# Edge aggregation of a graph layer: per-edge-block matmuls with accumulating DMAs, and edges sorted into cells with sums in PSUM

**Profile.** The page is one execution under the profiler, slowest core; times in us unless marked ns, Lnnn a source line. Parts: engine busy times, 40 slices in busy tenths (PEclk is TensorE's granted clock), DMA queues, the critical chain, the costliest instruction groups (busy, mean ns, idle before and its releaser), DMA issues. The chain is left out here.

```text
span 4465.7 us, 70709 instructions
## 1 busy us (share of the span) xinstructions
PE 3127.9 (70%) x16198; PEld 2548.6 (57%) x16198; DVE 2518.6 (56%) x10585; ACT 1267.2 (28%) x3231; POOL 3236.2 (72%) x2189
## 2 busy tenths in 40 slices
PE   1067666667666766666766666767656767999998
PEld 0055555555555555555555555555545557999997
DVE  2754444444444444444444444444448977777776
ACT  1122222222222222222222222222224542222222
POOL 0488888888888888888888888888874553555555
PEclk9588888887888888888888888888877768999999
DMA  9967676767676677767666666666669863343431
GB/s 387 344 88 89 87 89 85 89 88 89 86 89 87 85 89 88 89 85 89 88 82 79 79 78 80 79 79 78 78 85 313 278 213 118 115 128 106 144 105 62
DMA packets 480939, 523.73 MB, mean 117 GB/s; under 512 B 50078, under 2 KB 456937, under 8 KB 477268
## 3 DMA queue, kind: packets, MB, share of 16 engines
q0 software_dynamic: 262080, 255.26, 47.3%
q1 hardware_dynamic: 214740, 228.28, 16.1%
q10 hardware_dynamic: 4032, 39.06, 2.1%
HBM read 171.48 MB, written 371.73 MB: 122 GB/s over the span
## 5 line engine op out<-in xcount | busy, mean ns | idle before, releaser
L583 POOL DMA_INDIRECT acc_dram<-big x1664 | 2605.9, 1566 | 519.9 <-issue 369.2
L942 PE MATMUL ps<-big 128*128 128x128 f32 x3328 | 869.0, 381 | 961.1 <-DVE big L1226 945.3
L942 PEld LDWEIGHTS ps<-big 128*128 128x128 f32 x3328 | 608.8, 232 | 1292.2 <-DVE big L1226 950.5
L956 PE MATMUL ps<-big 128*128 128x256 f32 x3328 | 1062.8, 475 | 0.3 <-DMA big<-xs_dram 0.3
L1239 DVE TENSOR_TENSOR big<-big,acc_dump 128x4 int32<-128x4 f32 x416 | 68.0, 163 | 1484.4 <-DMA acc_dram<-big 1484.3
L785 ACT COPY big<-ps 128x512 f32<-128x512 f32 x832 | 486.9, 585 | 1352.2 <-PE ps L956 780.8
L956 PEld LDWEIGHTS ps<-big 128*128 128x128 f32 x3328 | 796.8, 253 | 127.0 <-DMA big<-xs_dram 0.5
L1224 DVE TENSOR_SCALAR big<-ps,big 128x128 f32<-128x128 f32 x1664 | 677.1, 407 | 77.4 <-issue 49.0
L779 ACT COPY big<-ps 128x256 f32<-128x256 f32 x832 | 309.5, 372 | 878.6 <-PE ps L942 878.5
L1226 DVE TENSOR_SCALAR big<-iota_f,big 128x128 f32<-128x128 f32 x1664 | 509.6, 306 | 0.0
L1229 DVE SCALAR_TENSOR_TENSOR big<-ps,big,earlier 128x128 f32<-128x128 f32 x1664 | 483.2, 350 | 0.0
(11 more groups left out here) (171 smaller groups left out, 3626.4 us busy)
## 6 DMA issues: line engine op xcount, KB each, us to landing
big<-acc_dram SPq DMA_DIRECT2D x98, 512.0 KB, 6.9
acc_dram<-big ACTq DMA_DIRECT2D x27, 1408.0 KB, 36.6
big<-xs_dram SPq DMA_DIRECT2D x208, 128.0 KB, 2.3
acc_dram<-big POOLq DMA_INDIRECT x1664, 3.8
big<-in_x_dram SPq DMA_DIRECT2D x28, 768.0 KB, 6.7
buf_dram<-big SPq DMA_DIRECT2D x69, 258.0 KB
big<-buf_dram SPq DMA_DIRECT2D x33, 516.0 KB
big<-in_L_ffn_w_dram SPq DMA_DIRECT2D x16, 1024.0 KB, 8.3
```

What stands on the lines that cost most here:

```text
L583: pool.indirect_dma_start(out=acc_flat, out_offset=bass.IndirectOffsetOnAxis(ap=idx_a[:, par, c:c + 1], axis=0), in_=rows[:, par, c, :], i ...
L942: mm = pe.matmul(bank(2 + c // 2, (c % 2) * P, (c % 2 + 1) * P), is_node[:, par, c, :], same_w[:, par, c, :], start=True, stop=True)
L956: mm = pe.matmul(bank(4 + 2 * par + c // 2, (c % 2) * D, (c % 2 + 1) * D), g_sb[:, par, c, :], window[:, g // 2, :], start=True, stop=True)
```

**Old kernel.**

| | us |
|---|---|
| median of 3 runs | 4467.04 |
| the profiled execution, its span | 4465.7 |
| PE busy | 3127.9 (70%) |
| PE weight loads busy | 2548.6 (57%) |
| DVE busy | 2518.6 (56%) |
| ACT busy | 1267.2 (28%) |
| POOL busy | 3236.2 (72%) |

**Task.**

```python
# 12500 nodes of 256 floats, 212500 edges (100000 random pairs both ways, and one loop per node),
# sorted by dst. GNN step, then a mixture-of-experts FFN that the change does not touch.
gathered = edge_val[:, None] * x[edge_col]               # edge_col = dst, x = layernorm(nodes)
e1 = jax.ops.segment_sum(gathered, edge_row, num_segments=12500)   # edge_row = src
e2 = e1 * (learnable_diag + 1.0)
out = (x - e2) @ weight + bias
```

**Modification.** Edges are sorted on the chip into cells. A group is 13 columns (1664 edges, one dst window of 128 nodes, 128 groups); a panel is 256 src nodes (49 panels); a cell (group, panel) has 32 slots. The stages are:

1. LayerNorm also stores each scaled row as three bf16 parts (high, middle, low) in xp_dram.
2. Ranking: for each of the 128 groups, one-hots of the panels (13 x 49), 20 bf16 matmuls with triangular and all-ones matrices, two ScalarE copies, a GpSimd product and a VectorE sum give each edge's rank in its cell. Edges over rank 32 are ranked again and go to 9 overflow columns of 32 slots per group.
3. Routing: for each group, one-hots of the cell column (13 x 58) and of the slot (13 x 32) on VectorE, two products with the edge's packed indices and weight on GpSimd, and 13 fp32 matmuls place them into cells. The rows are turned and stored (rel_dram, spill_dram).
4. Cells, in two halves of 64 groups with the windows resident in SBUF: for each of 2 x 49 panels, 8 steps m of two sets of 4 groups, 784 steps in all. A step has 24 bf16 matmuls with 32-column one-hots (the 4 groups of a set write 32 output partitions each, 3 parts are summed), a scale by the edge weight into high (ScalarE) and low (VectorE) fp32r parts, two 256-wide one-hots of the src node (VectorE), and 8 fp32r matmuls that add in PSUM over all 8 steps of the panel. The panel is then stored once into accumulator copy 2 or 3.
5. Overflow columns, 288 in all, interleaved with stage 4, go through a merge of equal nodes and accumulating indirect DMAs into copies 0 and 1.

If a window is too narrow or a group overflows beyond 288 slots, the general path of before is taken. Node stage and experts are unchanged.

```diff
@@ -34,7 +34,11 @@
 EPS = 1e-5
 COPIES = 4
 GC = 4
-BC = 8
+GCH = 13
+QG = 4
+PW = 256
+CAP = 32
+KOV = 9
...
+                def slots_load(h, n, k, after):
+                    if after is not None:
+                        sp.wait_ge(got, after)
+                    sp.dma_start(slot_oh[:, k, :, :].rearrange("p q n -> p (q n)"),
+                                 rel_dram[bass.ds(n, 1), h * HQ * P:(h + 1) * HQ * P].to_broadcast([P, HQ * P])).then_inc(slot_in[k], 16)
...
+            def select_rank(t, r):
+                pool.wait_ge(rank_copied, t + 1)
+                pool.tensor_tensor(rank_b[:, r, :, :], rank_b[:, r, :, :], in_pan[:, r, :, :], ALU.mult).then_inc(rank_sel, 1)
...
+                def slot_values(t):
+                    par = t % 2
+                    pool.wait_ge(col_made, t + 1)
+                    if t >= 2:
+                        pool.wait_ge(routed, t - 1)
+                    v = packed[:, t * GCH:(t + 1) * GCH]
+                    w = ecols[:, t * GCH:(t + 1) * GCH, 1]
+                    pool.tensor_tensor(slot_v[:, par, :, 0, :], in_slot[:, par, :, :], v.unsqueeze(2).to_broadcast([P, GCH, CAP]), ALU.mult)
...
+                def high_parts(h, i, m, first):
+                    pp = h * HCELL + 24 * i + m
+                    k = (m // 8) % 3
+                    act.wait_ge(got, pp + 1)
+                    if not (first and m < 4):
+                        act.wait_ge(added, pp - 3)
+                    for u in range(2):
+                        last = act.activation(part_hi[:, m % 4, u, :], bank((m + h * HCELL) % 3, u * D, (u + 1) * D), ACT.Copy, scale=col_st[:, k, 2 * (m % 8) + u, 1:2])
+                    last.then_inc(hi_made, 1)
...
+            def rank_edges(t, r, first):
+                pe.wait_ge(pan_made, t + 1)
+                if not first:
+                    pe.wait_ge(rank_copied, t - 3)
+                lo, hi = bank(2 * r, 0, 7 * NPAN), bank(2 * r + 1, 0, (GCH - 7) * NPAN)
+                pe.matmul(lo, upto[:, :], in_pan[:, r, 0:7, :].rearrange("p a b -> p (a b)"), start=True, stop=True)
+                pe.matmul(hi, upto[:, :], in_pan[:, r, 7:GCH, :].rearrange("p a b -> p (a b)"), start=True, stop=True)
+                for k in range(GCH - 1):
+                    if k < 6:
+                        pe.matmul(lo[:, (k + 1) * NPAN:7 * NPAN].rearrange("p (a b) -> p a b", b=NPAN), onesb[:, :],
+                                  in_pan[:, r, k:k + 1, :].to_broadcast([P, 6 - k, NPAN]), start=False, stop=True, skip_group_check=True)
+                    j = max(7, k + 1)
+                    mm = pe.matmul(hi[:, (j - 7) * NPAN:(GCH - 7) * NPAN].rearrange("p (a b) -> p a b", b=NPAN), onesb[:, :],
+                                   in_pan[:, r, k:k + 1, :].to_broadcast([P, GCH - j, NPAN]), start=False, stop=True, skip_group_check=True)
...
+                def route_edges(t):
+                    q, par = t // QG, t % 2
+                    pe.wait_ge(slot_made2, t + 1)
+                    if t % QG == 0 and q >= 4:
+                        pe.wait_ge(rows_copied, q - 3)
+                    o = bank(q % 4, 0, 2 * P)[0:NCOL, :].rearrange("p (a b) -> p a b", b=P)[:, :, (t % QG) * CAP:(t % QG + 1) * CAP]
+                    for k in range(GCH):
+                        mm = pe.matmul(o, in_col[:, par, k, :], slot_v[:, par, k, :, :], start=(k == 0), stop=(k == GCH - 1))
+                    mm.then_inc(routed, 1)
...
+                def gather_cells(h, i, m, first, from_start):
+                    if m >= 24:
+                        i, m, first, from_start = i + 1, m - 24, False, False
+                    pp = h * HCELL + 24 * i + m
+                    k = (m // 8) % 3
+                    if m % 8 == 0:
+                        pe.wait_ge(slot_oh_made, h * NPAN + 3 * i + m // 8 + 1)
+                    if from_start and m < 8 and m % 2 == 0:
+                        pe.wait_ge(win_in[m // 2], 16 * (WPH // 4) * (h + 1))
+                    if not (first and m < 3):
+                        pe.wait_ge(lo_made, pp - 2)
+                    for u in range(2):
+                        q = 2 * (m % 8) + u
+                        for c in range(3):
+                            for j in range(QG):
+                                mm = pe.matmul(bank((m + h * HCELL) % 3, u * D, (u + 1) * D)[j * CAP:(j + 1) * CAP, :], slot_oh[:, k, q, j * CAP:(j + 1) * CAP],
+                                               win[:, QG * q + j, c * D:(c + 1) * D], start=(c == 0), stop=(c == 2))
+                    mm.then_inc(got, 1)
...
+                def add_cells(h, i, m, first):
+                    pp = h * HCELL + 24 * i + m
+                    k = (m // 8) % 3
+                    pe.wait_ge(lo_made, pp + 1)
+                    if m % 8 == 0 and not first:
+                        pe.wait_ge(summed, h * NPAN + 3 * i + k - 2)
+                    for u in range(2):
+                        for w in range(2):
+                            for a, part in enumerate((part_hi, part_lo)):
+                                mm = pe.matmul(bank(3 + k, w * D, (w + 1) * D), node_of[:, m % 4, u, w * P:(w + 1) * P], part[:, m % 4, u, :],
+                                               start=(m % 8 + u + w + a == 0), stop=(m % 8 == 7 and u == 1 and a == 1), skip_group_check=True)
...
+                    pe.matmul(bank(7, 0, D), spill_same[:, s % 3, :], spill_g[:, s % 3, :], start=True, stop=True).then_inc(merged, 1)
...
+            def ln_split(j, h, first):
+                dve.wait_ge(ln_hi, j + 1)
+                if not first:
+                    dve.wait_ge(ln_parts, j)
+                dve.tensor_tensor(ln_r, ln_s[:, h, :, :], ln_p[:, h, :, 0:D], ALU.subtract).then_inc(ln_res, 1)
+                dve.wait_ge(ln_mid, j + 1)
+                dve.wait_ge(ln_res, j + 1)
+                dve.tensor_tensor(ln_p[:, h, :, 2 * D:3 * D], ln_r, ln_p[:, h, :, D:2 * D], ALU.subtract).then_inc(ln_parts, 1)
...
+            def find_panels(t, r, first):
+                if not first:
+                    dve.wait_ge(rank_sel, t - 3)
+                dve.tensor_tensor(in_pan[:, r, :, :], iota_pb[:, :].unsqueeze(1).to_broadcast([P, GCH, NPAN]),
+                                  pan_b[:, bass.ds(t * GCH, GCH)].unsqueeze(2).to_broadcast([P, GCH, NPAN]), ALU.is_equal).then_inc(pan_made, 1)
+
+            def take_rank(t, r):
+                dve.wait_ge(rank_sel, t + 1)
+                dve.tensor_reduce(rank_f[:, bass.ds(t * GCH, GCH)], rank_b[:, r, :, :], AX_X, ALU.add).then_inc(rank_red, 1)
...
+                def find_cells(t):
+                    par = t % 2
+                    if t >= 2:
+                        dve.wait_ge(routed, t - 1)
+                    at = slice(t * GCH, (t + 1) * GCH)
+                    dve.tensor_tensor(in_col[:, par, :, :], iota_f[:, 0:NCOL].unsqueeze(1).to_broadcast([P, GCH, NCOL]),
+                                      col_f[:, at].unsqueeze(2).to_broadcast([P, GCH, NCOL]), ALU.is_equal)
+                    dve.tensor_tensor(in_slot[:, par, :, :], iota_f[:, 0:CAP].unsqueeze(1).to_broadcast([P, GCH, CAP]),
...
+                def panel_slots(h, n, k, fills):
+                    dve.wait_ge(slot_in[k], 16 * fills)
+                    dve.tensor_copy(col_st[:, k, :, :], cells[:, h * HQ:(h + 1) * HQ, bass.ds(n, 1), :].rearrange("p q a b -> p q (a b)"))
+                    dve.tensor_scalar(slot_oh[:, k, :, :], slot_oh[:, k, :, :], part_f[:, 0:1], None, ALU.is_equal).then_inc(slot_oh_made, 1)
+
+                def match_nodes(h, i, m, first):
+                    k = (m // 8) % 3
+                    if m % 8 == 0:
+                        dve.wait_ge(slot_oh_made, h * NPAN + 3 * i + m // 8 + 1)
+                    if not (first and m < 4):
+                        dve.wait_ge(added, h * HCELL + 24 * i + m - 3)
+                    for u in range(2):
+                        dve.tensor_scalar(node_of[:, m % 4, u, :], iota_w[:, :], col_st[:, k, 2 * (m % 8) + u, 0:1], None, ALU.is_equal)
+
+                def low_parts(h, i, m):
+                    k = (m // 8) % 3
+                    dve.wait_ge(hi_made, h * HCELL + 24 * i + m + 1)
+                    for u in range(2):
+                        last = dve.scalar_tensor_tensor(out=part_lo[:, m % 4, u, :], in0=bank((m + h * HCELL) % 3, u * D, (u + 1) * D), scalar=col_st[:, k, 2 * (m % 8) + u, 1:2],
+                                                        in1=part_hi[:, m % 4, u, :].bitcast(F32), op0=ALU.mult, op1=ALU.subtract)
...
+                    dve.tensor_scalar(spill_same[:, s % 3, :], spill_src[:, s, :], spill_st[:, s, 0:1], None, ALU.is_equal).then_inc(spill_matched, 1)
+                    dve.scalar_tensor_tensor(out=spill_junk[:, s % 3, :], in0=spill_src[:, s, :], scalar=spill_st[:, s, 0:1], in1=earlier[:, :],
+                                             op0=ALU.is_equal, op1=ALU.mult, accum_out=sooner[:, s % 3, 0:1])
```

(252 more changed lines are left out.)

523 lines of the change are left out of this document (327 added, 196 removed).

**After the run.** New time over old: 1.0323, so slower.

After the change the kernel takes 4612.95 us (median of 4 runs, 4603.02 to 4616.78); before it took 4466.85 us in the same comparison. The ratio is 1.0323, 95% interval 1.0309 to 1.0338: 3.2% slower.

A forecast was written before the change was run, and what follows sets the result against it. GpSimd's edge loop, about 3110 us, goes; serial ranking, routing and cells, the largest term and paced by VectorE, replace it. 1358 + 40 + 320 + 450 + 2117 + 40 = 4325, so 4330 us, range 3880 to 4850.

The forecast's parts named there:

- with waits I take 2.7 us a step, 784 steps: 2117 us: Cells: VectorE's 1.8 us plus about 0.6 us for overflow columns and slot one-hots, 2.4 us, raised to 2.7 with waits.
- The engine that was to set the pace: Cells: VectorE at 2.4 us a step, above ScalarE at about 1.1 us.
- the forecast for TensorE: Cells, each step: 8 wide matmuls 1.2 us or less, 24 narrow ones about 1 us if four run side by side.
- The 288 overflow DMAs hide behind the cells: Overflow columns: their 288 DMAs run behind the cells' work, with no time of their own in the sum.
- Reloading the windows between halves: Cells, between the two halves: loading the windows again adds 40 us.
- The other terms: Stages outside the cells: ranking 320 us, routing 450 us, LayerNorm split 40 us, remaining kernel 1358 us.
- the sum of 4325: Whole kernel: 1358 remaining, 40 LayerNorm split, 320 ranking, 450 routing, 2117 cells, 40 window reload, in us.
- The danger that I named: Cells: 24 narrow matmuls run serially near 130 ns, about 4.8 us a step, ending near 5970 us; slower had 0.37.

**Why the prediction was wrong.**

Forecast were 4330 us (range 3880 to 4850) and a faster kernel; it took 4612.95 us against 4466.85 before, 3.2% more. The time lies in the range, but on the other side of the kernel before, and it came there by a way that the forecast doesn't name.

**The main cause of the slowdown is a reload that nothing hides.** The inputs of the overflow columns are loaded anew for each of 32 sets of groups, into a single buffer; each load takes 20 us from the last issue to the landing, and the engines stand still for about 17 us of it, 526 us in all by VectorE's idle time. With these inputs loaded only once the kernel took 4112.8 us, 500 us less and 8% faster than before. With the same bytes in larger pieces it took 4257.6 us, with the load also issued earlier 4195.9 us. All three are faster than before, so the sorting itself, ranking and routing included, was a gain, and the pauses are what made it a loss. Issued earlier but still in small pieces, the load left 439 us of pauses and a time of 4512.1 us. A second buffer was not tried.

**The step that failed: "with waits I take 2.7 us a step, 784 steps: 2117 us".** Of the 2.7 us, 2.4 were VectorE's work, and 0.3 (235 us in all) were for waits of no particular kind; the reload of the overflow inputs was put at nothing. It costs 526 us, once per set and not per step. The steps themselves were cheaper than forecast. With the inputs loaded once, 1880.2 us lie between the first and the last set's overflow copy on VectorE; less the 102.5 us of the window change they hold 752 steps, so a step is 2.36 us and 784 steps are 1850 us. To it come 526 us of pauses and about 105 us for the change of windows. The sum, 2481 us, is close to the 2470 us that the stage took; 2157 us were forecast.

**The engine that was to set the pace was the wrong one.** The forecast had VectorE at 2.4 us a step. It was busy 1.80 us a step (1413 us over 784), and TensorE 2.24 us (1756 us, with the inputs loaded once). In the forecast for TensorE, 8 wide matmuls at 164 ns are 1.3 us, not "1.2 us or less"; measured, they start 120 ns apart, 0.96 us for the eight.

**"The 288 overflow DMAs hide behind the cells" was true, and it was the wrong question.** The additions to DRAM cost nothing to the rest: GpSimd was busy 459 of 2470 us. What did not hide was the way in: 526 us of waits for the load of their inputs. The order can be read in the code ahead of any run: the load waits for the last overflow gather of a set, the next set's first step waits for the load, and there is one buffer.

**Reloading the windows between halves** was put at 40 us. VectorE waited 105.4 us there, for a slot load that stands in SyncE's queue behind the window loads. The queue needed 22.6 us to issue 16 of them and 72.0 us for the other 48, about 1.5 us each. In those 72 us the DMA engines were busy 51% of the time, so the issuing, rather than the 12 MB, sets this.

**The other terms** were near. Ranking took 258 us, plus 30 us for the second ranking, which had no term of its own (320 forecast for all of it). Routing took 462 us with the way to the first gather (450 forecast). The stages in front of the ranking took 38 us more (40 forecast). Of the 288 us between the sum of 4325 and the measured 4613, the cells and the change of windows make 313; the other parts together came out 25 us under their forecasts.

**The danger that I named did not come.** The strongest way to a slower kernel, which as a whole had a chance of 0.37, was the 24 narrow matmuls of a step running one after another, at near 130 ns each. The kernel became slower without that, so the chance was met by another cause. The trace has them overlapping: TensorE in order of time, one step up to its third wide matmul,

```profile
2049.60 0.84 PE L1278 MATMUL ps<-big 128*32 128x256 bf16 x24
2050.36 0.39 PE L1303 MATMUL ps<-part_hi,node_of 128*128 128x256 f32 x1
2050.59 0.28 PE L1303 MATMUL ps<-part_lo,node_of 128*128 128x256 f32 x1
2050.71 0.28 PE L1303 MATMUL ps<-part_hi,node_of 128*128 128x256 f32 x1
```

24 narrow ones in 0.84 us are 35 ns each, while the wide ones of the same 256 columns start 120 ns apart. The wide ones are fp32r and the narrow ones bf16, so a bf16 measure is needed too: the ranking passes 4459 columns of bf16 matmuls per group in 1.99 us (254.7 us for 128 groups), by which 256 columns are 114 ns, an estimate. The Trainium skill, "TensorE: Matmul & The Clock Gate", section "Part 3: Packing small matmuls", says that matmuls whose outputs lie in different strips of 32 partitions run side by side, and gives 2.38 times for three. By that rule the four-fold packing here pays, and the trace agrees, with 120 / 35 = 3.4 times (114 / 35 = 3.3 by the estimate).

**What a pause costs beyond itself.** Ahead of the pause the granted clock was 1.00, the upper of the two levels (2.4 GHz). With TensorE idle it fell to 0.50, the lower one (1.2 GHz), and over the 5 us behind the pause it was 0.57; wide matmuls then took 0.41 us each instead of 0.28. Over the whole stage of the cells TensorE was busy 1821 us with the pauses (mean granted clock 0.86) and 1756 us without them (0.95) for the same work, so about 65 us of matmul time go with the low clock. Little of it shows in the total: taking away 509 us of VectorE's wait gave back 500 us and not more.

**What to carry to other kernels.**

When a loop gets a side stream of inputs, follow its buffer: who frees it, who needs it next, and how many steps lie between. If the load takes longer than those steps (20 us against two steps of 2.4 us here), the difference is paid each time, however small the work is that needs it. And count the pieces of a broadcast load (one row read by all partitions), not only its bytes: laying the rows that are read together next to each other in DRAM was worth 355 us with nothing else changed.

**What the runs showed of the hardware that was not expected.**

The first of the three loads, 288 KB in 1152 pieces of 256 B, landed 10.9 us after its issue; in 128 pieces of 2304 B it took 5.8 us. The second, 576 KB, was issued 0.6 us behind the first. In 1152 pieces of 512 B it landed 17.4 us after its own issue, so 7.1 us after the first load; in 128 pieces of 4608 B it took 7.1 us from its issue and landed about 2 us after the first. The Trainium skill, "DMA: Bandwidth & Descriptors", section "Specifications", gives 512 B as the least piece for line rate. The 256 B pieces agree with it; the 512 B pieces, at that bound, were still slow here, where all partitions read the same rows.

The DMA engines were not the limit for all of that time. In the pause shown above, from 2050 to 2054 us, with the first two loads on their way and the third being issued, they were busy 14% of the time and moved 34 GB/s; from 2058 to 2065 they were busy 91% and moved 134 GB/s. No run here shows what held them back at first.

Loads of many small pieces also hold up the queue that issues what comes next: SyncE took 5.4 to 8.5 us to issue the window copy behind the two in the kernel after, and 5.3 to 8.3 us with the reload issued first. With the rows together, the order unchanged, the same issue took 0.53 us nearly every time.
